# Residual rows of the second layer: loaded again from HBM by SyncE where ScalarE copied them on the chip

**Trace summary.** One profiled execution on the slowest core, in us unless ns is written; L12 is line 12 of the kernel. 1 busy time (PEld: TensorE's weight loads), 2 busy tenths in 40 slices (PEclk: granted clock), 3 DMA queues, 4 the chain that ended last, 5 costly groups with the idle time before them and its releaser, 6 DMA issues.

```text
span 3000.7 us, 49305 instructions
## 1 busy us (share of the span) xinstructions
PE 2371.3 (79%) x11146; PEld 1907.8 (64%) x11147; DVE 1674.8 (56%) x3235; ACT 1158.6 (39%) x2430; POOL 936.2 (31%) x1257
## 2 busy tenths in 40 slices
PE   1245689984899994887996399997699995899974
PEld 1144567763787773666775278885588884687863
DVE  7864577753897763787664344443344441565531
ACT  3422345431565442677663333332233331212210
POOL 0474444333531122345443200113100122234433
PEclk9957889997999997999998699999799997999986
DMA  7643334333464343899775455334344443686542
GB/s 274 225 143 106 98 123 141 116 102 75 143 180 124 115 126 81 267 315 300 219 215 146 106 171 166 128 123 118 116 161 151 125 130 77 207 246 190 166 122 59
DMA packets 219607, 464.93 MB, mean 155 GB/s; under 512 B 29855, under 2 KB 31511, under 8 KB 214434
## 3 DMA queue, kind: packets, MB, share of 16 engines
q1 hardware_dynamic: 163986, 330.99, 33.2%
q0 software_dynamic: 55568, 133.38, 19.2%
HBM read 295.83 MB, written 168.92 MB: 155 GB/s over the span
## 4 chain that ended last, share of the span: by engine, by line
PE 43%; DMA 20%; issue 13%; DVE 8%; POOL 7%; POOLq 3%; ACT 3%; DVEq 1%; SPq 1%; ACTq 0%
PE bank L913 12%; PE bank L915 12%; PE bank L914 12%; DMA G<-h,mstage 12%; PE bank L880 4%; POOL ntab L519 3%; PE bank L906 3%; DMA XR<-h 2%; DMA XR<-in_x,astage 2%; DVE V L1625 1%; DVE work L1553 1%; DMA X<-h 1%; DVE work L1595 1%; DMA X<-in_x 1%; DMA X<-h,gstage 1%
## 5 line engine op out<-in xcount | busy, mean ns | idle before, releaser
L913 PE MATMUL bank<-W,xhi 128*128 128x512 f32 x1920 | 830.8, 433 | 14.7 <-DVE xlo L1542 14.5
L914 PE MATMUL bank<-W,xhi 128*128 128x512 f32 x1920 | 780.3, 406 | 0.0
L915 PE MATMUL bank<-W,xlo 128*128 128x512 f32 x1920 | 780.1, 406 | 0.0
L1542 DVE TENSOR_TENSOR xlo<-bank,xhi 128x512 fp32r<-128x512 f32 x480 | 330.8, 689 | 534.9 <-ACT xhi L1046 529.0
L1046 ACT CAST xhi<-bank 128x512 fp32r<-128x512 f32 x480 | 280.8, 585 | 834.1 <-PE bank L880 832.6
L1595 DVE TENSOR_TENSOR work<-bank,bias 128x512 f32<-128x512 f32 x480 | 330.8, 689 | 274.7 <-PE bank L915 268.3
L913 PEld LDWEIGHTS bank<-W,xhi 128*128 128x128 f32 x1920 | 383.0, 199 | 94.3 <-DVE xlo L1542 16.6
L915 PEld LDWEIGHTS bank<-W,xlo 128*128 128x128 f32 x1920 | 379.0, 197 | 89.3
L880 PE MATMUL bank<-ident,X 128*128 128x128 f32 x1920 | 296.6, 278 | 166.2 <-DMA X<-h,gstage 96.7
L914 PEld LDWEIGHTS bank<-W,xhi 128*128 128x128 f32 x1920 | 382.5, 199 | 67.7
L1111 ACT CAST vhi<-bank 128x512 fp32r<-128x512 f32 x192 | 112.7, 587 | 748.0 <-PE bank L906 748.0
(11 more groups left out here) (241 smaller groups left out, 2868.5 us busy)
## 6 DMA issues: line engine op xcount, KB each, us to landing
h<-OUT SPq DMA_DIRECT2D x400, 256.0 KB
X<-h SPq DMA_DIRECT2D x400, 256.0 KB, 2.9
XR<-h SPq DMA_DIRECT2D x80, 256.0 KB, 5.2
x<-Y SPq DMA_DIRECT2D x80, 256.0 KB, 5.3
XR<-x SPq DMA_DIRECT2D x80, 256.0 KB, 3.5
X<-in_x SPq DMA_DIRECT2D x10, 1024.0 KB, 6.8
XR<-in_x SPq DMA_DIRECT2D x10, 1024.0 KB
h<-G SPq DMA_DIRECT2D x10, 1024.0 KB, 4.8
```

What stands on the lines that cost most here:

```text
L913: mm(h, hi[:, c, :], W[:, w, c, :], start=first and c == 0, stop=False, skip_group_check=True)
L914: mm(h, hi[:, c, :], W[:, w + 1, c, :], start=False, stop=False, skip_group_check=True)
L915: last = mm(h, lo[:, c, :], W[:, w, c, :], start=False, stop=final and c == KC - 1, skip_group_check=True)
L1542: v.tensor_tensor(xlo[:, j % 2, :, :].rearrange("p c k -> p (c k)"), psT[j % 2][:, :], xhi[:, j % 2, :, :].bitcast(F32).rearrange("p c k - ...
```

**Old kernel.**

| what | value |
|---|---|
| median of 3 runs | 2997.43 us |
| profiled execution | 3002.47 us, span 3000.7 us |
| TensorE busy / VectorE / ScalarE / GpSimd | 2371.3 / 1674.8 / 1158.6 / 936.2 us |
| hardware DMA queue (SyncE's) | 330.99 MB, 33.2% of 16 engines |
| HBM traffic | 155 GB/s over the span |
| ScalarE copy XR<-X (layers 1 and 2) | 160 times, median 622 ns |
| VectorE residual sum OUT<-work,XR (layers 1 and 2) | 160 times, median 692 ns |
| SyncE load X<-h | 256 KB, 2.8 us to landing in 800 to 920 us, 5.1 us in 1300 to 1500 us |

**Reference program.**

```python
def _L0_gnn_ref(x, edge_index, W_l, W_r, b, ln_g, ln_b):
    ...
    for i in range(W_l.shape[0]):          # 3 layers
        x_in = x
        agg = jax.ops.segment_sum(x[src], tgt, num_segments=n) * inv_cnt
        h = agg @ W_l[i].T + x @ W_r[i].T + b[i]
        mu = jnp.mean(h, axis=-1, keepdims=True)
        var = jnp.mean(jnp.square(h - mu), axis=-1, keepdims=True)
        h = (h - mu) * jax.lax.rsqrt(var + LN_EPS) * ln_g[i] + ln_b[i]
        h = jax.nn.relu(h)
        x = h + x_in                       # the residual
    return x
...
h = jnp.maximum(_layernorm(x, axis=-1), 0.0)
x = x + _L0_gnn_ref(h, edge_index, ...)
h = jnp.maximum(_layernorm(x, axis=-1), 0.0)
x = x + _L1_gnn_ref(h, ...)                # 3 layers more, without norm and residual
```

**Modification.** In the second layer (l = 1) ScalarE's copy of X to XR is gone. SyncE loads the same rows a second time from HBM instead, with the function that the third layer used already: behind each X load, a load of XR for the tile two before it, which waits until VectorE has read the buffer (`out_ready`). VectorE's residual sum waits for that load, with a wait of its own (`wait_alone` puts the wait on a separate instruction), in place of the wait for the copy. The X loads no longer wait for the copies. The first layer keeps the copy, the third its loads, whose counts start later.

```diff
--- before.py
+++ after.py
@@ -406,8 +406,6 @@
 
                 n = (l * NQ + q) * QUAD + j
                 wait_alone(sp, h_ready, n + 1)
-                if l < LA - 1:
-                    wait_alone(sp, xr_ready, n + 1)
                 sp.dma_start(X[:, j, :, :], H[l][ds((QUAD * q + j) * P, P), :]
                              .rearrange("p (c k) -> p c k", c=KC)).then_inc(x_loaded[j], 16)
 
@@ -422,17 +420,20 @@
                 wait_alone(sp, out_ready, n + 1 + OUT_CREDIT)
                 sp.dma_start(H[l + 1][ds((QUAD * q + j) * P, P), :], OUT[:, j, :]).then_inc(out_stored[j], 16)
 
-            def load_input(q, j):
-
-                wait_alone(sp, x1_ready, QUAD * q + j + 1)
-                sp.dma_start(XR[:, j, :], H[LA - 1][ds((QUAD * q + j) * P, P), :]).then_inc(xr_loaded[j], 16)
-
-            def load_input_lagged(q, j):
+            def load_input(l, q, j):
+
+                if l < LA - 1:
+                    wait_alone(sp, out_ready, (l * NQ + q) * QUAD + j + 1)
+                else:
+                    wait_alone(sp, x1_ready, QUAD * q + j + 1)
+                sp.dma_start(XR[:, j, :], H[l][ds((QUAD * q + j) * P, P), :]).then_inc(xr_loaded[j], 16)
+
+            def load_input_lagged(l, q, j):
 
                 if j >= 2:
-                    load_input(q, j - 2)
+                    load_input(l, q, j - 2)
                 else:
-                    load_input(quad_before(q), QUAD + j - 2)
+                    load_input(l, quad_before(q), QUAD + j - 2)
 
             def store_x1(q, j):
                 wait_alone(sp, x1_ready, QUAD * q + j + 1 + LAG)
@@ -444,20 +445,20 @@
                 store_tile(l, q, j)
 
             for l in range(L):
-                if l == LA - 1:
+                if 0 < l < LA:
                     sp.wait_ge(out_ready, l * NT + OUT_CREDIT)
                     for j in range(2):
                         sp.wait_ge(out_stored[j], 16 * (l * NQ + 1))
-                        load_input(0, j)
+                        load_input(l, 0, j)
                 for j in range(QUAD):
                     if l:
 
                         sp.wait_ge(out_stored[j], 16 * (l * NQ + 1))
                         load_tile(l, 1, j)
-                    if l == LA - 1:
+                    if 0 < l < LA:
                         if j < 2:
                             sp.wait_ge(out_stored[j + 2], 16 * (l * NQ + 1))
-                        load_input(*((1, j - 2) if j >= 2 else (0, j + 2)))
+                        load_input(l, *((1, j - 2) if j >= 2 else (0, j + 2)))
                     if l == L - 1:
                         load_x1(1, j)
                     elif j == QUAD - 1:
@@ -469,17 +470,17 @@
                     for j in range(QUAD):
                         if l:
                             load_tile(l, q + 1, j)
-                        if l == LA - 1:
-                            load_input_lagged(q + 1, j)
+                        if 0 < l < LA:
+                            load_input_lagged(l, q + 1, j)
                         if l == L - 1:
                             load_x1(q + 1, j)
                         elif j < QUAD - 1:
                             store(l, within(q - 1, 0, NQ - 3), j + 1)
                         else:
                             store(l, q, 0)
-                if l == LA - 1:
+                if 0 < l < LA:
                     for j in (QUAD - 2, QUAD - 1):
-                        load_input(NQ - 1, j)
+                        load_input(l, NQ - 1, j)
                 if l < L - 1:
 
                     for j in range(QUAD):
@@ -710,7 +711,7 @@
             def gather_x_again(q, j):
                 n = QUAD * q + j
 
-                wait_alone(pool, xr_loaded[j], 16 * q + 16)
+                wait_alone(pool, xr_loaded[j], 16 * ((LA - 2) * NQ + q) + 16)
                 nc.gpsimd.tensor_copy(astage[:, j:j + 1], pos_read_i[:, ds(n, 1)]).then_inc(y_staged, 1)
                 wait_alone(pool, y_staged, n + 1 + LAG)
                 pool.indirect_dma_start(
@@ -1044,7 +1045,7 @@
 
                 act.wait_ge(h_ready, n + 1 + H_CREDIT - 2)
                 nc.scalar.copy(xhi[:, j % 2, :, :].rearrange("p c k -> p (c k)"), psT[j % 2][:, :]).then_inc(xhi_ready, 1)
-                if l < LA - 1:
+                if l == 0:
 
                     act.wait_ge(out_ready, n + 1)
                     nc.scalar.copy(XR[:, j, :], X[:, j, :, :].rearrange("p c k -> p (c k)")).then_inc(xr_ready, 1)
@@ -1562,7 +1563,10 @@
                 n = (l * NQ + q) * QUAD + j
                 dve.wait_ge(h_shifted, n + 1 + LAG)
                 if l < LA - 1:
-                    dve.wait_ge(xr_ready, n + 1 + XR_CREDIT)
+                    if l == 0:
+                        dve.wait_ge(xr_ready, n + 1 + XR_CREDIT)
+                    else:
+                        wait_alone(dve, xr_loaded[j], 16 * ((l - 1) * NQ + q) + 16)
                     dve.wait_ge(out_stored[j], 16 * (l * NQ + q) + 16)
                     v.scalar_tensor_tensor(OUT[:, j, :], T2, 0.0, XR[:, j, :], ALU.max, ALU.add).then_inc(out_ready, 1)
                 else:
```

**Outcome.** New time over old: 1.003, so close to no change.

The changed kernel takes 3006.42 us (median of 20 runs, 2990.75 to 3018.35) against 2995.92 us of the kernel before (20 runs beside it). The ratio is 1.003 with a 95% interval of 1.0018 to 1.0042: slower by 0.3%, about 9 us (5 to 13 by the interval; the two medians lie 10.5 us apart). That is more than the 3 us that the sum gave, and inside the range.

The account below looks back on a forecast made before the run. VectorE was taken to bound the second layer's light tiles, TensorE and then GpSimd's gathers the heavy ones. Costs of 1.4 + 1.5 + 0.8, less about 0.7, gave 3 us more: 3000.5 us, between 2994 and 3011.

Parts of the forecast that it names:

- the sum: Whole kernel: 1.4 + 1.5 + 0.8, less about 0.7, is 3 us more, 0.1%; within 0.2% had chance 0.64.
- the price of the wait: VectorE, reciprocal to residual sum in the second layer: one added wait costs 0.03 us for each of 48 light tiles, 1.4 us.
- the light tiles become DMA-bound: Second layer: X comes 0.2 us late per tile, 48 tiles lose 10 us, about 3010 us; slower by over 0.2% had 0.28.
- copies off the chain: ScalarE, second layer: removing 80 copies of 0.62 us, about 50 us of work off the chain, gives back 0 to 2 us.
- the loads stay below the limit: Second layer's light tiles: 80 added 256 KB loads give 269 GB/s, DMA share about 0.9, close to the limit but below it.
- the start of the layer: Second layer's start, X load on the chain for 7.85 us: two or three more loads in its queue may cost 1 to 2 us.
- the gathers: Gather-bound end of the second layer: the extra loads meet GpSimd's gathers and cost an estimated 0.5 to 1 us.

**Why the forecast was right in its range and wrong in its size.**

**The main cause.** The change made the kernel 0.3% slower because VectorE, which bounds the light tiles of the second layer, got a wait of its own, and that wait takes 0.15 to 0.20 us of a tile although it is always met at once. The light tile went from 3.27 to 3.46 us; 0.187 us times 48 light tiles is 9.0 us, as much as the measured loss of 0.3%. With that wait alone put into the kernel before, no load added and the copies kept, the light tile was 3.46 us and the kernel took 3011.35 us, 0.43% more (interval 0.26 to 0.59%). With all 80 loads kept and the wait moved to ScalarE, the light tile was 3.27 us and the kernel 0.09% from the kernel before (interval -0.07 to +0.24%).

The sum is not as neat as 9.0 us makes it look. From the first bias sum of the second layer to that of the third the profiles have 437.4 us before, 450.6 in the changed kernel, 450.9 with the wait alone and 440.4 with the loads alone: the layer lost 13.3 us, 4 us more than the wait of the light tiles explains, most of it at the seventh tile and in the heavy tiles (below). In the same profiles the third layer, whose code is the same but for one count, is 6.8 us shorter in the changed kernel (495.6 against 502.3 us), within what it varies among all six profiles, 493.7 to 502.3 us.

**The step that failed: the price of the wait.** The forecast named the right instruction on the right engine and priced it at 0.03 us a tile, 1.4 us in all. It compared the step from the reciprocal to the residual sum in the second layer, 0.24 us, with the same step in the third, 0.27 us, where such a wait stands already. But the steps of one quad are not alike: in the second layer, for three tiles a wait's value is computed behind the reciprocal, from the loop's register, and for the fourth it is not. Those three have 0.23 to 0.24 us and the fourth 0.12 us. The one taken from the second layer was one of the three, the one taken from the third layer was a fourth tile. A whole turn of the third layer in the trace of the kernel before, with no step held up by a late load, was this:

```profile
1341.28 0.15 DVE L1582 RECIPROCAL ystat<-ystat 128x1 f32<-128x1 f32 x1
1341.75 0.69 DVE L1572 SCALAR_TENSOR_TENSOR Y<-work,XR 128x512 f32<-128x512 f32 x1 [0.31 <-issue]
...
1345.05 0.15 DVE L1582 RECIPROCAL ystat<-ystat 128x1 f32<-128x1 f32 x1
1345.51 0.69 DVE L1572 SCALAR_TENSOR_TENSOR Y<-work,XR 128x512 f32<-128x512 f32 x1 [0.30 <-issue]
...
1348.81 0.15 DVE L1582 RECIPROCAL ystat<-ystat 128x1 f32<-128x1 f32 x1
1349.18 0.69 DVE L1572 SCALAR_TENSOR_TENSOR Y<-work,XR 128x512 f32<-128x512 f32 x1 [0.21 <-issue]
...
1352.48 0.16 DVE L1582 RECIPROCAL ystat<-ystat 128x1 f32<-128x1 f32 x1
1352.75 0.69 DVE L1572 SCALAR_TENSOR_TENSOR Y<-work,XR 128x512 f32<-128x512 f32 x1
```

The steps are 0.47, 0.46, 0.37 and 0.27 us. Against 0.23, 0.23, 0.23 and 0.12 us in the second layer, like with like, that is 0.24, 0.23, 0.14 and 0.15 us, 0.19 us on average and some 9 us for 48 tiles. The third layer's waits are not quite the same, but the size was there to be read.

**Where the range was luck.** The sum of 3 us and the best chance, 0.64 for a time within 0.2%, both went with the price that failed; slower by more had 0.28. The range reached to 3011 us for the sake of another case, that the light tiles become DMA-bound and X comes 0.2 us late for each of 48 tiles, 10 us in all. That case hit the size and missed the mechanism: the wait alone makes the 0.19 us a tile without any load.

**Where the 0.19 us go.** In VectorE's queue one instruction between the two operations became three, and each of them starts about 0.1 us after the one before it, however short that was. From the chain of the changed kernel (start and length in us; the semaphore instruction, the computation behind it, the residual sum):

```profile
802.36 0.02 DVEq L317
...
802.46 0.05 DVEq L1570
...
802.57 0.06 DVE OUT L1571
```

So the step goes by their number: 0.12 us with none behind the reciprocal (the fourth tile before), 0.23 with one (the other tiles before), 0.33 with two (the new value computed, on an ordinary wait) and 0.42 with three (the change). The separate semaphore instruction with a constant to wait for, where nothing is computed ahead of it, is 50 ns long instead of 21 and lengthened the step by 0.13 us (0.15 us on the fourth tile). The Trainium skill, in "Perfetto Trace Analysis", section "Identifying Dependency Chains", says that an instruction that waits on several engines may have EventSemaphore instructions put in front of it with the further conditions. The trace of the kernel before agrees, with an EVENT_SEMAPHORE of 21 ns at the line of the ordinary wait for the copy; the one behind the reciprocal in the changed kernel is another, the increment that the kernel itself writes for its separate wait. The Trainium skill's "VectorE: DVE Perf Modes", section "The DRAIN you can't avoid", reports that a semaphore after each of eight copies cost nothing extra over one after the last. No run here repeats that; what was measured here is another case, an increment on an instruction of its own behind a reciprocal of 0.16 us, and it cost 0.13 us.

**What held: copies off the chain.** The 80 copies of 0.62 us on ScalarE were expected to give back 0 to 2 us of their 50. With the loads kept and the wait moved to ScalarE the copies are gone, VectorE's work is as before, and its light tiles take as long as before, 117.77 against 117.81 us for 36. So taking this work from an engine that idles gave these tiles nothing that shows; no run takes the copies away without adding the loads.

**What held: the loads stay below the limit.** The forecast was 269 GB/s and a DMA share of about 0.9 with a tile of 3.29 us; with the loads at an unchanged tile the stretch shows 258 GB/s and 0.83, and the 36 light tiles are no longer than before.

**Not settled: the start of the layer and the gathers.** The load on the chain at the layer's start, forecast to cost 1 to 2 us more, went from 7.85 to 9.29 us:

```profile
785.22 9.29 DMA X<-h
```

This is the changed kernel's chain. The seventh tile, which waits there, took 4.89 us to the next bias sum before, 6.93 in the changed kernel and 7.39 with the loads alone, but also 6.75 with the wait alone, where that load took 9.12 us and none was added. Part of the difference is TensorE's clock. TensorE stands idle while the load is under way, and after it the granted clock stayed at the upper level before and was at the lower one, 1.2 GHz, for some of the time in the changed kernel, where products took 0.43 us instead of 0.23:

```profile
790.00:800.00 10.00, 9.58 (x48) 8.00 (x49) 8.26 (x16) 6.06 (x15) 5.77 (x8) 1.00 0.64 203
...
790.00:800.00 10.00, 6.71 (x27) 5.10 (x27) 6.21 (x12) 2.49 (x7) 4.97 (x6) 0.83 0.86 306
```

The first line is the kernel before, the second the changed one; with the wait alone and with the loads alone the clock column has 0.83 as well. Of six profiles the load took 7.72, 7.85 and 9.12 us in the three without added loads and 8.83, 9.26 and 9.29 in the three with them. That leans to the loads, and one profile of each does not show it.

From the forty-ninth bias sum to the last of the layer, the heavy tiles with their gathers, it is 248.7 us before, 251.1 after, 251.7 with the wait alone and 249.5 with the loads alone. That leans to the wait, but in the third layer the same stretch varied between 285.9 and 293.1 us, so nothing is read from 3 us there.

**What to carry to other kernels.**

A wait that is always met is not free on the engine that sets the pace: count the queue's instructions that it adds there, above all behind a short operation, and let an engine that idles do the waiting and raise one semaphore that the pacing engine waits for already. When the price of a step is read from a place where it stands already, compare rows of the same kind: look at a whole turn of the unrolled loop on both sides before one row of each is taken. And where busy time is unchanged but fewer instructions fit in a stretch, look at the gaps that the profile calls "issue".

**What was not expected of the hardware.**

VectorE's queue is hidden behind a 128x512 operation and not behind a small one. From the bias sum to the scaling, both of about 0.7 us, it is 0.60 us in all tiles, though computations of 57 ns for the scaling's wait stand in the queue. Behind a reciprocal of 0.16 us each further instruction of the queue moved the next operation by about 0.10 us (a semaphore instruction of 50 ns by 0.13 to 0.15 us), two to five times the length that the profile gives it. So the price is counted in instructions, not in their busy time. What the engine's queue does between the end of one and the start of the next was not tried.
